# A decoder layer on Trainium2: second layer written out with new engine shares, expert results added in memory, early gathers, front reordered

## The chip, the cores and the metric

The program runs on one core of one Trainium2 chip. A core has TensorE (matrix products; its weight loads are counted apart as PEld), VectorE (DVE), ScalarE (ACT), GpSimd (POOL) and SyncE (SP, here an issuer of transfers), each with its own instruction queue, which the program writes directly and ties together with semaphores. The metric is device time in microseconds (us), the median of three runs.

## What is computed

1024 tokens (16 batches of 64) of width 512 pass three sublayers. Cut to what matters:

```
x = x + xattn(layernorm(x), ctx, mask)     # 16 heads, 512 context rows per batch
x = x + attn(layernorm(x))                 # the "second layer"
x = x + experts(layernorm(x))              # 8 experts, top 2

# attn, with V = its input and cumsum along the 64 positions of a batch:
K    = exp(V Wk1 + bk1)
S    = cumsum(K * V) / (cumsum(K) + 1e-6)
Q    = sigmoid(V Wq1 + bq1);   O_ar = S * Q
E    = V - shift(O_ar)         # shift: the row of the position before
K2   = sigmoid(0.02 / sqrt(512) * (shift(V) Wk2 + bk2))
O_ma = cumsum(K2 * E) * Q2     # Q2: a scaled, shifted Q
out  = (O_ar + O_ma) Wproj + bproj

# experts: softmax of the router's logits, the best two per token, softmax of these two
out  = sum over the two of share * ((silu(x Wgate) * (x Wup)) Wdown)
```

## The kernel before

Products are made in three passes: each operand is split in a high part and a rest (`hi`, `lo`), and `split_matmul` (L1286 to L1288) issues hi·hi, lo·hi and hi·lo. The high part is a ScalarE copy, the rest a VectorE subtraction (L812).

*Front* (to about 50 us). The input is normalised and transposed, and eight products `proj` make the queries, four blocks of columns for each half of the tokens. ScalarE evicts each into `qT` (`query_out`, L591). For batch 0 it also spreads the queries into `qbd_hi` (`queries(0, 0)`, eight copies of 32x256, L583) and makes `ctx_hi` from the context's two halves (`context`). In before the order after the fourth eviction is: fourth weight, the eight `qbd_hi` copies, eviction 4, the two context copies, evictions 5 to 7. The attention over 16 batches follows and is not touched.

*Second layer* (613 to 781 us). Four steps `g` of 256 tokens each, each in two units `u` of 512 columns; two tiles `t` of 128 tokens per step. `steps` runs step 0, a loop over steps 1 and 2, and step 3. Per unit there are three products (`unit_products`: keys, queries, keys2; 24 starts of 256 columns each, 144 for the two units of a step), ScalarE's `gates` (L699, `key_exp`, `query_tanh`, `key2_tanh`), GpSimd's `key_times_value` (L487) and VectorE's chain. The chain is `chain_front` (scan `key_sum` L1009, plus 1e-6 L1011, reciprocal L1013), `chain_middle` (scan L1019, product `state` L1021) and `chain_back` (L1030 to L1045, ending in `mixed_out`). ScalarE's `mixed_high` makes `o_hi` (L708), VectorE's `mixed_rest` `o_lo` (L1050). Each link counts up the semaphore `links`, `LINKS` per unit. When both units of a step are done, TensorE projects them (`second_output`, 24 starts of 512 columns into `swap0` and `swap1`), VectorE adds the result to `resid` (L1059), takes statistics (L1065, L1069), GpSimd makes `rstd3` (L478, L480), VectorE normalises (`xn3_now`, L1075), TensorE transposes it (`normed_turned`, L1449), ScalarE copies it out (`x3T`, L714), and sixteen small products give the router's logits (`router_logits`, L1456, copied by ScalarE at L719). GpSimd adds the bias `bproj_row` to `resid` (L505) and copies `xn3_now` to `xn3` (L495), which SyncE stores to `normed_rows`. For the next step VectorE makes `xn2` (`second_normed`, L989), TensorE transposes it (`turned2`, L1416, into the banks of `keys10` and `queries10`), ScalarE copies it out twice (`x2T_hi`, `x2T`, L684 and L685) and VectorE takes the rest `x2T_lo` (L812). The order on each engine is written out by hand in its `step(g)`.

*Routing* (781 to 805 us). A chain of small VectorE and TensorE operations (L1145 to L1213) yields `token_of` (the rows that each tile of 128 slots gathers), `result_of` (where it stores) and `share`. The signal `routed` is given when both index tables are made.

*Expert stage* (805 to 1149 us). 19 of the tiles hold slots here. For tile `t` GpSimd gathers rows of `normed_rows` into `xg` (`tokens`, L521), and after VectorE's copy `y_sb` (L1231) stores it to a scratch tensor `results` (`result`, L527), one row for each token and choice; row 0 takes the unused slots. The gather for tile `t + 1` is issued in tile `t`.

*End.* After the last store SyncE loads `results` back (L381, eight loads), VectorE blends the two rows of each token into `resid` with their shares (L1279, sixteen), and SyncE stores `out` (L385).

## Time and profile before

| what | us |
|---|---|
| median of 3 runs (1173.74 to 1174.91) | 1174.48 |
| profiled execution | 1175.64 |
| its span | 1173.9 |
| TensorE busy in it | 1067.7 |
| VectorE busy | 904.1 |
| ScalarE busy | 590.8 |
| GpSimd busy | 172.7 |

The profiled execution is 1.74 us longer than its span, which is what lies around it, and 1.16 us longer than the median. Busy times are sums over stages with different limits; which engine sets the pace is read from each stage by itself. In a row of windows a stretch of the span is followed by its length, then by busy us and the count of instructions of TensorE, its weight loads, VectorE, ScalarE and GpSimd, then the clock that TensorE was granted (1.00 is 2.4 GHz), the share of the transfer engines and GB/s. A bracket behind a row of a timeline holds the idle time of the engine before it and what ended it. Buffer numbers are left out of the names.

### The profile page before, as it was taken

The numbers are of one execution on the slowest core, as the hardware profiler recorded it, in microseconds if no ns is written. First come the engines' busy times: TensorE is split into PE (matmuls) and PEld (weight loads), VectorE is DVE, ScalarE is ACT, GpSimd is POOL, SyncE is SP. The second block draws the span as 40 slices with busy tenths as digits, with TensorE's granted clock in tenths as the row PEclk, the third lists the DMA queues.
The fourth block names the chain that finished last, engine by engine and source line by source line (L and its number), as shares of the span: only waits on it lengthen the run. The fifth ranks groups of instructions, "written<-read, shape, count | busy, mean of one in ns | idle before, by whom it ended". The sixth has DMA issues, their size and how long they took to land.

```text
span 1173.9 us, 18092 instructions
## 1 busy us (share of the span) xinstructions
PE 1067.7 (91%) x5462; PEld 905.2 (77%) x5463; DVE 904.1 (77%) x1714; ACT 590.8 (50%) x1092; POOL 172.7 (15%) x181
## 2 busy tenths in 40 slices
PE   4999999999999999999968788856999999999991
PEld 3788888888888888888857688745888888888880
DVE  5599899898989989898977989956367665665644
ACT  3577666677766667766643222232245543443420
POOL 4511001111101111100103322301011110110110
PEclk9999999999999999999988888967999999999996
DMA  5210111110111111011012200236056554354106
GB/s 224 90 37 10 46 45 45 45 45 5 40 45 45 45 45 40 5 45 45 1 73 81 72 1 0 94 122 242 19 211 226 190 205 170 136 212 172 36 26 225
DMA packets 19443, 101.39 MB, mean 86 GB/s; under 512 B 3344, under 2 KB 3344, under 8 KB 12240
## 3 DMA queue, kind: packets, MB, share of 16 engines
q1 hardware_dynamic: 16288, 90.74, 21.4%
q0 software_dynamic: 3120, 10.23, 2.6%
q8 instruction: 17, 0.28, 0.1%
q14 instruction: 18, 0.15, 0.0%
HBM read 91.78 MB, written 9.18 MB: 86 GB/s over the span
## 4 chain that ended last, share of the span: by engine, by line
PE 74%; DVE 14%; issue 4%; ACT 4%; DMA 2%; POOL 0%; DVEq 0%; ACTq 0%; SPq 0%; POOLq 0%
PE proj L1286 10%; PE proj L1288 10%; PE proj L1287 10%; PE turn L1398 3%; PE gate L1286 3%; PE gate L1287 3%; PE gate L1288 3%; PE up L1288 3%; PE up L1286 3%; PE up L1287 3%; PE y_ps L1286 3%; PE y_ps L1288 3%; PE y_ps L1287 3%; PE mix L1342 3%; PE score L1388 2%
## 5 line engine op out<-in xcount | busy, mean ns | idle before, releaser
L812 DVE TENSOR_TENSOR w_lo<-w_raw,w_hi 128x2048 fp32r<-128x2048 f32 x48 | 108.4, 2289 | 44.2 <-ACT w_hi L746 38.9
L653 ACT ACTIVATE keys<-proj 64x512 fp32r<-64x512 f32 x128 | 76.0, 594 | 103.4 <-PE proj L1288 101.7
L422 POOL TENSOR_TENSOR qbd_lo<-qT,qbd_hi 32x256 fp32r<-32x256 f32 x64 | 48.8, 762 | 479.5 <-PE score L1389 458.6
L746 ACT ACTIVATE w_hi<-w_raw 128x2048 fp32r<-128x2048 f32 x48 | 90.0, 1909 | 48.2 <-PE y_ps L1288 29.3
L781 ACT ACTIVATE gate_tanh<-gate 128x512 f32<-128x512 f32 x38 | 22.8, 601 | 168.0 <-PE up L1288 168.0
L1286 PE MATMUL proj<-ctx_hi,wk_hi 128*128 128x512 f32 x256 | 101.6, 397 | 1.8 <-issue 0.8
L1286 PE MATMUL proj<-wv_hi,ctx_hi 128*128 128x512 f32 x256 | 102.7, 401 | 0.0
L1287 PE MATMUL proj<-wv_lo,ctx_hi 128*128 128x512 f32 x256 | 100.2, 391 | 0.0
L1288 PE MATMUL proj<-wv_hi,ctx_lo 128*128 128x512 f32 x256 | 100.1, 391 | 0.0
L912 DVE CUSTOM_DVE_ANT_0 soft<-score,mask_add 128x512 f32<-128x512 f32 x128 | 85.9, 688 | 18.3 <-issue 13.9
L1287 PE MATMUL proj<-ctx_lo,wk_hi 128*128 128x512 f32 x256 | 100.0, 391 | 0.0
L1288 PE MATMUL proj<-ctx_hi,wk_lo 128*128 128x512 f32 x256 | 99.9, 390 | 0.0
L658 ACT ACTIVATE soft<-soft,neg_max 128x512 f32<-128x512 f32 x128 | 92.2, 724 | 13.1 <-DVE neg_max L912 12.1
L812 DVE TENSOR_TENSOR keys<-proj,keys 64x512 fp32r<-64x512 f32 x128 | 88.2, 689 | 8.1 <-ACT keys L653 5.1
L662 ACT ACTIVATE pt_both<-turn 128x512 fp32r<-128x512 f32 x128 | 72.8, 595 | 37.2 <-PE turn L1398 36.8
L812 DVE TENSOR_TENSOR pt_both<-turn,pt_both 128x512 fp32r<-128x512 f32 x128 | 86.1, 682 | 3.0 <-ACT pt_both L662 2.0
L1219 DVE SCALAR_TENSOR_TENSOR silu<-gate_tanh,gate 128x512 f32<-128x512 f32 x38 | 26.1, 687 | 80.3 <-ACT gate_tanh L781 79.5
L1342 PE MATMUL mix<-pt_both,v_both 128*128 128x256 f32 x512 | 73.7, 290 | 2.2 <-DVE aT L947 2.2
L924 DVE TENSOR_SCALAR soft<-soft,row_inv 128x512 f32<-128x512 f32 x128 | 69.5, 543 | 4.5
L1342 PEld LDWEIGHTS mix<-pt_both,v_both 128*128 128x128 f32 x512 | 67.0, 191 | 7.7 <-DVE aT L947 2.4
L1398 PE MATMUL turn<-ident,soft 128*128 128x128 f32 x512 | 69.7, 274 | 0.0
L1398 PEld LDWEIGHTS turn<-ident,soft 128*128 128x128 f32 x512 | 60.8, 141 | 8.6 <-issue 0.2
(251 smaller groups left out, 2750.4 us busy)
## 6 DMA issues: line engine op xcount, KB each, us to landing
w_raw<-in_gate_up SPq DMA_DIRECT2D x16, 2048.0 KB, 7.8
ctx_raw<-in_ctxT SPq DMA_DIRECT2D x16, 1024.0 KB, 4.8
w_raw<-in_down SPq DMA_DIRECT2D x16, 1024.0 KB, 4.8
mask_raw<-in_mask SPq DMA_DIRECT2D x32, 128.0 KB, 2.5
w_raw<-results SPq DMA_DIRECT2D x8, 512.0 KB, 8.4
resid<-in_x SPq DMA_DIRECT2D x2, 1024.0 KB, 7.8
l_raw<-in_wk SPq DMA_DIRECT2D x2, 1024.0 KB, 6.0
normed_rows<-xn SPq DMA_DIRECT2D x8, 256.0 KB, 6.5
```

The source lines that it names most:

```text
L653: nc.scalar.activation(keys[own, j, half, :], proj[u % 2][own, :], ACT.Copy).then_inc(kv_hi, 1)
L658: nc.scalar.activation(probs[:, j % 4, :], scores[:, j % 2, :], ACT.Exp, bias=neg_max[:, j:j + 1], scale=-1.0, accum_out=row_sum[:, j:j + ...
L662: nc.scalar.activation(pt_both[:, 0, j, :, :], turn[j % 2][:, :].rearrange("p (c n) -> p c n", c=C), ACT.Copy).then_inc(pt_hi_done, 1)
L746: nc.scalar.activation(hi, raw, ACT.Copy).then_inc(piece_hi[n], 1)
L812: return nc.vector.tensor_tensor(out_lo, whole, hi.bitcast(F32), ALU.subtract)
L912: nc.vector.tensor_tensor_reduce(out=scores[:, j % 2, :], in0=score[j % 2][:, :], in1=mask_add[:, :], scale=-SCALE, scalar=3e38, op0=ALU.a ...
L924: nc.vector.tensor_scalar(probs[:, j % 4, :], probs[:, j % 4, :], row_inv[:, j:j + 1], None, ALU.mult).then_inc(p_done, 1)
L1286: pe.matmul(out_, l_hi, r_hi, start=first, stop=False)
L1287: pe.matmul(out_, l_hi, r_lo, start=False, stop=False)
L1288: return pe.matmul(out_, l_lo, r_hi, start=False, stop=last)
L1342: last = pe.matmul(mix[k % 2][:, 256 * n:256 * n + 256], v_both[:, kt, m, :, :].rearrange("p l n -> p (l n)"), pt_both[:, :, m, kt, :], st ...
L1398: last = pe.transpose(turn[j % 2][:, P * kt:P * kt + P], probs[:, j % 4, P * kt:P * kt + P], ident[:, :])
```

## The change

*Front.* `queries` takes a list of heads. The order after the fourth weight is now: eviction 4, the two context copies, eviction 5, four `qbd_hi` copies, eviction 6, the other four, eviction 7.

*Second layer.* All steps are written out, and the work is dealt out anew:
- `second_normed` and the normalisation for the experts (`third_normed`) go from VectorE to ScalarE, in two passes each (subtract the mean, then scale), from `minus_mean2` and `minus_mean3`, which GpSimd makes. `third_normed` writes `xn3` itself, so GpSimd's copy goes.
- The 1e-6 is added by ScalarE (`key_sum_eps`), so `LINKS` falls from 11 to 10.
- The bias `bproj` enters as two rows (high part and rest) times a row of ones, in TensorE's accumulation (`bproj_rows`, two starts of 512 columns per tile); GpSimd's addition goes.
- `x2T_hi` and `x2T_lo` have two buffers, and step 1 is transposed into `swap`, so TensorE makes the products of the next step's first unit within this step. `key_value` and `mixed_out` have one buffer now instead of two.
- The order on every engine is new. Among it: VectorE's `second_output` stands between `chain_middle` and `chain_back`; ScalarE's `mixed_high(g, 1)` stands behind `router_logits(g - 1)`.
- SyncE stores each tile of `resid` to `out` (`residual_row`) as soon as the second layer has made it.

*Expert results.* `results` goes. GpSimd's `result` stores with an add in memory directly into `out`, at row `added_to`, and waits for the store before (`y_stored`). The indices of unused slots lie past the end and are dropped. The share of each slot is gathered (`share_slots`, one number per partition) from `share_rows`, which GpSimd stores once, and VectorE scales `y_sb` with it in place of the copy. The loads back, the blends and the last stores go. Before the first adding store stands a wait for all rows of `resid` (`rows_kept`).

*Early gathers.* The gathers of tiles 0 and 1 are issued at once, and tile `t` issues that of `t + 2`.

The diff, cut to its core. Buffers and banks:

```diff
-LINKS = 11
+LINKS = 10
...
-            x2T_hi, x2T_lo = sbb("x2T_hi", [P, C, STEP], F32R), sbb("x2T_lo", [P, C, STEP], F32R)
+            x2T_hi, x2T_lo = ([sbb(f"x2T_{part}{n}", [P, C, STEP], F32R) for n in range(2)] for part in ("hi", "lo"))
...
+            def turn2(g, t):
+                return swap[t] if g == 1 else (keys1[0], queries1[0])[t]
```

SyncE:

```diff
+            def residual_row(i):
+                sp.wait_ge(l2_done, i + 1)
+                sp.dma_start(out[P * i:P * i + P, :], resid[:, i, :]).then_inc(rows_kept, 16)
...
-            for i in range(NT):
-                first = 1 + TOP * P * i
-                sp.dma_start(back[i], results[first:first + TOP * P, :].rearrange("(p k) d -> p k d", k=TOP)
-                             ).then_inc(back_in[i], 16)
-            for i in range(NT):
-                sp.wait_ge(blended, TOP * i + TOP)
-                sp.dma_start(out[P * i:P * i + P, :], resid[:, i, :]).then_inc(stored, 16)
```

GpSimd:

```diff
+            def share_slots(t, par):
+                if t >= 2:
+                    pool.wait_ge(y_out, t - 1)
+                nc.gpsimd.indirect_dma_start(
+                    out=slot_share[par][:, :], out_offset=None, in_=share_rows[:, :],
+                    in_offset=bass.IndirectOffsetOnAxis(ap=share_of[:, t:t + 1], axis=0)).then_inc(share_in[par], 16)
...
             def result(t, par):
                 pool.wait_ge(y_out, t + 1)
+                if t >= 1:
+                    pool.wait_ge(y_stored, 16 * t)
                 nc.gpsimd.indirect_dma_start(
-                    out=results[:, :], out_offset=bass.IndirectOffsetOnAxis(ap=result_of[:, t:t + 1], axis=0),
-                    in_=y_sb[par][:, :], in_offset=None).then_inc(y_stored, 16)
+                    out=out[:, :], out_offset=bass.IndirectOffsetOnAxis(ap=added_to[:, t:t + 1], axis=0),
+                    in_=y_sb[par][:, :], in_offset=None, bounds_check=TOK - 1, oob_is_err=False,
+                    compute_op=ALU.add).then_inc(y_stored, 16)
...
             def tile(t):
-                if t >= 1:
-                    pool.wait_ge(xgt_mm, t)
-                tokens(t + 1, 1 - t % 2)
+                if t + 2 <= SLOT_TILES:
+                    pool.wait_ge(xgt_mm, t + 1)
+                    tokens(t + 2, t % 2)
+                if t == 0:
+                    pool.wait_ge(places_made, 1)
+                    pool.wait_ge(share_kept, 16)
+                    pool.wait_ge(rows_kept, 16 * NT)
+                share_slots(t, t % 2)
                 if t >= 1:
                     result(t - 1, 1 - t % 2)
```

ScalarE:

```diff
-            act.wait_ge(zeros_made, 5)
-            act.wait_ge(q_out, 4)
-            queries(0, 0)
             query_out(4)
             for half in range(2):
                 context(0, half)
-            for n in range(5, 8):
-                query_out(n)
+            query_out(5)
+            act.wait_ge(zeros_made, 5)
+            act.wait_ge(q_out, 4)
+            queries(0, 0, range(2))
+            query_out(6)
+            queries(0, 0, range(2, 4))
+            query_out(7)
...
+            def third_normed(g, t):
+                i = g * 2 + t
+                act.wait_ge(mean3_done, g + 1)
+                act.wait_ge(rstd3_done, g + 1)
+                nc.scalar.activation(xn3[:, i, :], resid[:, i, :], ACT.Identity, bias=minus_mean3[:, t:t + 1]).then_inc(xn3_centred, 1)
+                act.wait_ge(xn3_centred, i + 1)
+                nc.scalar.activation(xn3[:, i, :], xn3[:, i, :], ACT.Copy, scale=rstd3[:, t:t + 1]).then_inc(xn3_done, 1)
+            def key_sum_eps(g, u):
+                n = g * 2 + u
+                act.wait_ge(eps_made, 1)
+                act.wait_ge(links, n * LINKS + 1)
+                nc.scalar.activation(key_sum[:, :], key_sum[:, :], ACT.Identity, bias=key_eps[:, 0:1]).then_inc(eps_added, 1)
...
+            for g in range(1, STEPS):
+                key_sum_eps(g, 0)
+                if g < STEPS - 1:
+                    for t in range(2):
+                        turned2(g + 1, t)
+                    if g < STEPS - 2:
+                        for t in range(2):
+                            second_normed(g + 2, t)
+                gate(g, 1, 0)
+                gate(g, 1, 1)
+                mixed_high(g, 0)
+                gate(g, 1, 2)
+                third_normed(g - 1, 0)
+                key_sum_eps(g, 1)
+                third_normed(g - 1, 1)
+                if g < STEPS - 1:
+                    for k in range(3):
+                        gate(g + 1, 0, k)
+                normed_turned(g - 1)
+                router_logits(g - 1)
+                mixed_high(g, 1)
```

VectorE:

```diff
+            for g in range(1, STEPS):
+                key_scan(g, 0)
+                mixed_rest(g - 1, 1)
                 chain_middle(g, 0)
+                second_output(g - 1)
                 chain_back(g, 0)
+                dve.wait_ge(l2_done, g * 2)
+                third_stats(g - 1)
+                dve.wait_ge(bn3, g * 2)
+                third_means(g - 1)
+                if g < STEPS - 1:
                     for t in range(2):
                         turned2(g + 1, t)
+                key_scan(g, 1)
+                mixed_rest(g, 0)
                 chain_middle(g, 1)
                 chain_back(g, 1)
...
-                nc.vector.tensor_copy(y_sb[par][:, :], y_ps[:, :]).then_inc(y_out, 1)
+                dve.wait_ge(share_in[par], (t + 2 - par) * 8)
+                nc.vector.tensor_scalar(y_sb[par][:, :], y_ps[:, :], slot_share[par][:, :], None, ALU.mult).then_inc(y_out, 1)
```

TensorE:

```diff
+            def bproj_rows(t):
+                pe.wait_ge(bproj_split, 3)
+                pe.matmul(swap[t][:, :], ones_r[:, :], bproj_hi[:, :], start=True, stop=False)
+                pe.matmul(swap[t][:, :], ones_r[:, :], bproj_lo[:, :], start=False, stop=False)
...
+            for g in range(1, STEPS):
+                second_output(g - 1)
+                if g < STEPS - 1:
+                    for t in range(2):
+                        turned2(g + 1, t)
+                unit_products(g, 1)
+                if g < STEPS - 1:
+                    unit_products(g + 1, 0)
+                normed_turned(g - 1)
+                router_logits(g - 1)
```

The order on VectorE in the middle of the second layer shows where the projection is read and how far `o_lo` stands from it. Before, in the loop's step, behind the `mixed_out` of the step's first unit (rows named ISA are register and wait instructions):

```order
L1059 TENSOR_TENSOR resid<-swap0,resid 128x512
L1059 ISA
L1059 TENSOR_TENSOR resid<-swap1,resid 128x512
L986 ISA
L989 ISA x2
L989 TENSOR_SCALAR xn2<-resid,meanvar2,rstd2 128x512
L989 ISA x2
L989 TENSOR_SCALAR xn2<-resid,meanvar2,rstd2 128x512
L1065 BN_STATS stats3<-resid 128x6 x2
L1050 SCALAR_TENSOR_TENSOR o_lo<-mixed_out0,o_hi 128x512
L1069 BN_AGGR meanvar3<-stats3 128x2 x2
L1075 TENSOR_SCALAR xn3_now<-resid,meanvar3,rstd3 128x512 x2
```

And after, at the start of a step, behind the `mixed_out` of the step before:

```order
L1054 SCALAR_TENSOR_TENSOR key_sum<-carry,key_exp0 128x512
L1095 SCALAR_TENSOR_TENSOR o_lo<-mixed_out,o_hi 128x512
L1060 SCALAR_TENSOR_TENSOR value_sum<-carry,key_value 128x512
L1062 RECIPROCAL key_inv<-key_sum 128x512
L1064 TENSOR_TENSOR state<-value_sum,key_inv 128x512
L1103 TENSOR_TENSOR resid<-swap0,resid 128x512
L1103 TENSOR_TENSOR resid<-swap1,resid 128x512
L1073 SCALAR_TENSOR_TENSOR o_ar2<-query_tanh0,state 128x512
```

The read of `swap` has moved from behind the whole chain of the unit to three operations behind the `o_lo` that the projection waits for, and both normalisations have left the queue.

The order on ScalarE at the turn from one step to the next shows what `o_hi` stands behind. Before, in the last step:

```order
L699 ACTIVATE key_exp1<-keys11,bk1_col 128x256 x2
L699 ACTIVATE query_tanh1<-queries11,bq1_col 128x256 x2
L699 ACTIVATE key2_tanh1<-keys21,bk2_col 128x256 x2
L714 ACTIVATE x3T<-swap0 128x512
L714 ACTIVATE x3T<-swap1 128x512
L719 ACTIVATE logits<-swap0 128x8
L719 ACTIVATE logits<-swap1 128x8
L708 ACTIVATE o_hi<-mixed_out1 128x512
```

And after, in a middle step:

```order
L711 ACTIVATE xn3<-xn3,rstd3 128x512
L717 ACTIVATE key_sum<-key_sum,key_eps 128x512
L709 ACTIVATE xn3<-resid,minus_mean3 128x512
L711 ACTIVATE xn3<-xn3,rstd3 128x512
L729 ACTIVATE key_exp0<-keys10,bk1_col 128x256 x2
L729 ACTIVATE query_tanh0<-queries10,bq1_col 128x256 x2
L729 ACTIVATE key2_tanh0<-keys20,bk2_col 128x256 x2
L744 ACTIVATE x3T<-swap0 128x512
L744 ACTIVATE x3T<-swap1 128x512
L749 ACTIVATE logits<-swap0 128x8
L749 ACTIVATE logits<-swap1 128x8
L738 ACTIVATE o_hi<-mixed_out 128x512
```

The gates ahead of the router's copies are now those of the next step's first unit, and four normalising passes and a pass for the 1e-6 stand in the same queue.

GpSimd's transfers at the start of the expert stage, before:

```order
L521 DMA xg0<-normed_rows,token_of 128x512
L521 DMA xg1<-normed_rows,token_of 128x512
L521 DMA xg0<-normed_rows,token_of 128x512
L527 DMA results<-y_sb0,result_of 2049x512
L521 DMA xg1<-normed_rows,token_of 128x512
L527 DMA results<-y_sb1,result_of 2049x512
```

And after:

```order
L504 DMA xg0<-normed_rows,token_of 128x512
L528 DMA share_rows<-share 128x16
L504 DMA xg1<-normed_rows,token_of 128x512
L504 DMA xg0<-normed_rows,token_of 128x512
L511 DMA slot_share0<-share_rows,share_of 128x1
L504 DMA xg1<-normed_rows,token_of 128x512
L511 DMA slot_share1<-share_rows,share_of 128x1
L519 DMA out<-y_sb0,added_to 1024x512
```

Each gather of rows now stands one store earlier, a gather of shares has come in ahead of each store, and the stores go to `out`.

## Rows read from the trace of the kernel before

**Rows 1.** Windows: stretch, length, busy PE, PEld, DVE, ACT, POOL; PEclk, DMA, GB/s

```profile
613.30:781.30 168.00, 133.96 (x812) 125.20 (x812) 140.91 (x155) 50.20 (x98) 47.43 (x49) 0.81 0.18 65
...
805.00:1149.30 344.30, 340.83 (x1596) 282.19 (x1596) 202.50 (x197) 129.73 (x137) 43.82 (x35) 0.99 0.43 154
1149.30:1173.90 24.60, 0.00 (x0) 0.00 (x0) 12.71 (x17) 0.00 (x0) 1.08 (x2) 0.58 0.73 267
```

**Rows 2.** Timeline of ScalarE, then TensorE, front: start, duration, operation [idle before <-releaser]

```profile
39.23 3.47 ACT L583 ACTIVATE qbd_hi<-qT 32x256 fp32r<-32x256 f32 x8
42.73 0.69 ACT L591 ACTIVATE qT<-proj,bq_col 128x512 f32<-128x512 f32 x1
...
49.28 0.69 ACT L591 ACTIVATE qT<-proj,bq_col 128x512 f32<-128x512 f32 x1 [2.03 <-PE proj L1288]
...
43.56 0.47 PE L1286 MATMUL proj<-v_both,pt_both 128*128 128x512 f32 x1 [1.32 <-ACT qT L591]
```

**Rows 3.** VectorE by line, second layer: operation, busy us, mean ns, idle before

```profile
L1013 DVE RECIPROCAL key_inv<-key_sum 128x512 f32<-128x512 f32 x8 | 26.8, 3353 | 0.3
...
L1011 DVE TENSOR_SCALAR key_sum<-key_sum 128x512 f32<-128x512 f32 x8 | 6.6, 822 | 0.3
L989 DVE TENSOR_SCALAR xn<-resid,meanvar,rstd 128x512 f32<-128x512 f32 (+1 forms) x8 | 5.9, 783 | 0.8 <-DVE resid L1059 0.8
L1075 DVE TENSOR_SCALAR xn_now<-resid,meanvar,rstd 128x512 f32 (+1 forms) x8 | 5.8, 762 | 3.3 <-POOL rstd L480 3.3
```

**Rows 4.** Timeline of VectorE, second layer, at the turns of its loop

```profile
665.29 0.69 DVE L1050 SCALAR_TENSOR_TENSOR o_lo<-mixed_out,o_hi 128x512 fp32r<-128x512 f32 x1 [0.70 <-ACT o_hi L708]
...
684.66 1.93 DVE L1075 TENSOR_SCALAR xn_now<-resid,meanvar,rstd 128x512 f32 x2 [1.10 <-POOL rstd L480]
...
700.98 0.69 DVE L1050 SCALAR_TENSOR_TENSOR o_lo<-mixed_out,o_hi 128x512 fp32r<-128x512 f32 x1 [0.70 <-ACT o_hi L708]
...
736.66 0.69 DVE L1050 SCALAR_TENSOR_TENSOR o_lo<-mixed_out,o_hi 128x512 fp32r<-128x512 f32 x1 [0.70 <-ACT o_hi L708]
...
767.22 0.69 DVE L1050 SCALAR_TENSOR_TENSOR o_lo<-mixed_out,o_hi 128x512 fp32r<-128x512 f32 x1 [0.70 <-ACT o_hi L708]
```

**Rows 5.** Windows, second layer, cut where TensorE's clock changes

```profile
666.00:672.00 6.00, 5.96 (x14) 4.70 (x15) 5.91 (x4) 1.45 (x4) 4.71 (x3) 0.51 0.00 0
...
699.00:718.70 19.70, 19.70 (x144) 18.74 (x143) 17.98 (x21) 5.24 (x12) 4.75 (x3) 1.00 0.00 0
...
729.00:733.40 4.40, 4.30 (x20) 4.30 (x21) 4.03 (x7) 0.00 (x0) 0.00 (x0) 0.51 0.00 0
```

**Rows 6.** Groups by line and shape, second layer: TensorE, then ScalarE

```profile
L1456 PE MATMUL swap<-router_sb,x3T 128*128 128x8 f32 x64 | 12.4, 332 | 0.0
L1449 PE MATMUL swap<-ident,xn_now 128*128 128x128 f32 x32 | 7.0, 391 | 15.0 <-DVE xn_now L1075 15.0
...
L708 ACT ACTIVATE o_hi<-mixed_out 128x512 fp32r<-128x512 f32 x8 | 5.1, 632 | 61.0 <-DVE mixed_out L1045 61.0
```

**Rows 7.** Stores, then gathers, of the expert stage: issue ns min/median/max; landing

```profile
L527 POOL DMA_INDIRECT results<-y_sb,result_of x19: 984/990/1012, 841.2 to 1150.3; - x19
...
DMA to landing us min/median/max: 2.7/2.8/3.7
...
L521 POOL DMA_INDIRECT xg<-normed_rows,token_of x20: 941/976/3059, 796.8 to 1126.0; - x20
...
DMA to landing us min/median/max: 3.2/4.3/9.3
```

**Rows 8.** Timeline of the end: VectorE, GpSimd, SyncE's queue, VectorE

```profile
1149.33 0.69 DVE L1231 COPY y_sb<-y_ps 128x512 f32<-128x512 f32 x1 [3.21 <-PE y_ps L1288]
...
1150.30 0.98 POOL L527 DMA_INDIRECT results<-y_sb,result_of  x1 [6.92 <-DVE y_sb L1231]
...
1153.22 4.47 SPq L381 DMA_DIRECT2D w_raw<-results  x8
...
1161.31 9.75 DVE L1279 SCALAR_TENSOR_TENSOR resid<-w_raw,share,resid 128x512 f32<-128x512 f32 x12 [1.35 <-DMA w_raw<-results]
```

386 lines of the change are left out of this document (183 added, 203 removed).

## The prediction

> **What bounds the kernel now.** I read the windows by stage first, then the waits and the timeline of the second layer, and the timeline of the end. [rows 1] splits the span in the three parts that the change touches. In the expert stage TensorE is busy for 340.83 of 344.30 us at full clock: nothing that shortens another engine's work there can show. In the second layer (168.00 us) TensorE has 133.96 us of busy time but at a mean granted clock of 0.81, while VectorE has 140.91 us: VectorE carries that stage. In the last 24.60 us TensorE does nothing at all: that stretch is a chain of transfers and VectorE work behind the last expert tile.
>
> [rows 4] shows how VectorE paces the second layer. One turn of the loop is the distance from one `o_lo` after a 0.70 us wait for ScalarE to the next such row: 700.98 - 665.29 = 35.69 us. Inside it VectorE waits only twice, 0.70 us for `o_hi` and 1.10 us for GpSimd's `rstd`. The last turn (736.66 to 767.22) has no next step to prepare. [rows 5] shows the other thing to watch: each time TensorE comes back from a pause in this layer it runs at the lower of its two levels (1.2 GHz, a granted clock of 0.51) for 6.00 or 4.40 us, and in between at 2.4 GHz (1.00). Now that costs nothing, because VectorE is behind anyway.
>
> **The change part by part.** All terms are set against the profiled execution, 1175.64 us, of which the span is 1173.9; the median of the three runs is 1174.48, so 1.16 is taken off at the end.
>
> *Front.* The seventh product of the queries waits 1.32 us for ScalarE [rows 2], whose eviction at 42.73 stands behind eight small `qbd_hi` copies of 3.47 us together. The change puts the evictions and the two context copies ahead and deals the eight copies out in fours between the evictions. The 1.32 us wait goes, the 0.47 us restart matmul goes back to about half, and the last eviction (49.28) moves up by the same amount, and with it the first product of the attention: 1.5 us. The GpSimd subtractions that follow the eight copies start later, but their reader stands two products behind the start. Bounds: 0 if the context's data were late, 1.8 if the hop is shorter too. The attention loop behind it is bound by TensorE and passes the shift on.
>
> *Second layer, what VectorE loses.* Eight normalisations `xn2` (5.9 us) and eight `xn3_now` (5.8) go to ScalarE as two passes each, eight additions of 1e-6 (6.6) go to ScalarE as one pass each [rows 3]. Per turn that is a quarter of 18.3, so 4.6 us; the 1.10 and 0.70 us waits have other work in them now. VectorE's own floor for a turn is 35.69 - 4.6 - 1.8 = 29.3 us. GpSimd loses its eight bias additions and eight copies, TensorE gets four bias rows of 512 columns per turn in exchange.
>
> *Second layer, what takes the place.* In the new order VectorE reads the projection (`resid<-swap`) directly after `state`: a scan, the 3.35 us reciprocal [rows 3] and a product, some 5.3 us, behind the `o_lo` that lets TensorE begin it, where it used to come only after the whole half chain. TensorE begins cold. At full clock [rows 5] has 144 starts in 19.70 us, 24 of them 512 columns wide and 120 of them 256: 0.117 us for 256 columns, 0.235 for 512. At the lower clock 14 starts of 512 take 6.00 us, 0.43 each. With about 5 us cold (between 4.40 and 6.00) the 28 matmuls take 5 + 16.4 x 0.235 = 8.9 us, so VectorE stands still for some 3 us there: the floor becomes about 32.3.
>
> TensorE's own line gives the same figure. From `o_lo`: projection 8.9; eight transposes of the next step, 1.0 (half of a quarter of the 7.0 us in [rows 6], as these run warm); 144 products of 256 columns, 16.9; the first transposes of `xn3`, ScalarE's copy of them, 0.6 each; sixteen router starts 2.5 (a quarter of 12.4 us is 3.1 at mostly the lower clock, warm about 1.9); the logits copy 0.2. That is 30.7. Then comes the new coupling: ScalarE's `o_hi` of this turn is queued behind that logits copy, 0.63 [rows 6], and VectorE's `o_lo` needs 0.69 more. 32.1 us. So a turn takes about 32.3 instead of 35.69: 3.4 saved, in two turns 6.8.
>
> The start of the layer: VectorE loses two `xn2` and two additions (a quarter of 5.9 and of 6.6 in [rows 3], 3.1 us) and a 0.70 us wait, but the third weight's copy on ScalarE is now queued behind four two-pass normalisations and comes some 2 us later by the time it is needed: 2 us saved (bounds 0 and 4). The last turn was 767.22 - 736.66 = 30.56 us long and had no such stall; with it, and with what leaves VectorE, I get 31.2: 0.6 lost. After it, ScalarE makes the last `xn3` in two passes for each of two tiles (0.69 with a bias, as in [rows 2], and about 0.6) where VectorE took under 1 us for both: 2.6 - 0.9, half of it beside TensorE's transposes, 0.8 lost. Sum for the layer: 6.8 + 2 - 0.6 - 0.8 = 7.4 saved. Bounds: 0 (the stalls eat all) and 16 (TensorE stays warm: the projection 6.6 and router 1.9, a turn at VectorE's 29.3, 6.4 twice; a start of 4; the last turn level; 0.8 lost).
>
> *Routing.* One copy more stands ahead of `routed`, and its followers only ahead of work that waits for the first gather: 0.2 lost. The two gathers ahead hide nothing: TensorE is already at 340.83 of 344.30.
>
> *Expert stage.* Per tile GpSimd issues one gather of 128 shares more, and its store now adds in memory and waits for the store before. Issue and landing of a plain store take 2.8 us, of a gather 4.3 [rows 7]; the stores stand (1150.3 - 841.2)/18 = 17.2 us apart. The scaling by the share replaces a copy of the same size. 0.
>
> *End.* Now: last `y_sb` copy 1149.33, store 1150.30, eight loads from 1153.22, sixteen blends to 1171.06, last rows stored, 1173.9 [rows 8]. All of it behind the store goes; the rows without the expert part are written to `out` during the layer. What stays is the store, now adding. No row has its price. From below the plain store, 2.8; from above a store plus a gather, as memory is read first, 7.1. I take 4.5, nearer to the store, because the 0.99 us of issue is paid once: 1150.30 + 4.5 + 0.1 = 1154.9, 19.0 saved (16.4 to 20.7). The Trainium skill's page "DMA: Bandwidth & Descriptors", section "Anatomy of one DMA", puts about 2.0 us of every such transfer down to waiting for memory to confirm, plus its bytes; an estimate from it is 2.6 for the plain store, where the row has 2.8, and 4.6 with a second trip for the read, which would make the sum 0.1 us longer.
>
> Sum: 1.5 + 7.4 - 0.2 + 19.0 = 27.7; 1175.64 - 27.7 = 1147.9; less 1.16, **1146.7 us**.
>
> **The rivals.**
> A. *TensorE stays at 2.4 GHz through the layer.* For: the new order has it run ahead by one half step, so its pauses get shorter. Against: transposes and router starts with waits between them still stand ahead of each projection, and [rows 5] has a cold restart after just that. Layer 16 instead of 7.4: 1138.
> B. *The work moved off VectorE was not the bound; the new coupling is.* If the cold stretch is 6 us, the router takes its 3.1 and the two-pass normalisations on ScalarE delay its `o_hi`, a turn is back at 35 and the layer saves nothing: 1154.
> C. *Slower.* The adding stores are a chain of 19, each waiting for the one before, and VectorE's next `y_sb` waits for that chain. Up to about 16.2 us per store (17.2 less copy and hop) the chain is hidden; beyond it each microsecond counts 18 times, and the saved 28 us are gone at 17.8 us per store. At 20 us the time is 1146.7 + 18 x 3.8 = 1215. For: nothing here has the price of an adding store, and weight loads run beside it. Against: the two nearest rows are 2.8 and 4.3. The same page of the Trainium skill, section "Rules for kernel authors", has it that an accumulating DMA must not run beside another access of the same bytes and that the earlier one is to be waited for; this kernel's new wait is that rule, so the chain can't be loosened.
>
> **How the numbers follow.** Forecast 0.58 (own range 1142 to 1151), A 0.20, B 0.17, C 0.05. The range for 8 in 10 reaches to A's time less a little and over B's: 1137 to 1155. About 0.2% (2.3 us) is what a measurement of this kernel can tell from no change. The forecast, A and B all lie below that, C mostly above: faster 0.95, same 0.01, slower 0.04.
>
> **What would show it.** Right: the span ends 4 to 6 us behind the last `y_sb`, with one GpSimd issue in between; `resid<-swap` shows a wait of 2 to 4 us for TensorE in each of three turns; `o_lo` to `o_lo` is 32 to 33 us; the window behind each projection's start has a clock near 0.5; the first attention product starts near 48.5. Wrong: a turn of 29 to 30 with the clock at 1.00 (A), a turn over 34 (B), `y_sb` waiting for the store (C), or a landing over 7 us.

## The result and the profile after

The changed kernel takes 1159.22 us (median of 4 runs, 1158.51 to 1161.05), the kernel before 1174.66 in the same comparison: a ratio of 0.9873 [0.986, 0.9887]. That is 15.4 us faster. 1146.7 was predicted, in a range of 1137 to 1155, so the direction came true and the size did not: little more than half of the expected gain is there. The profiled execution took 1159.13 us, its span is 1157.2 against 1173.9.

First, the windows of the three stages, of the changed kernel (columns as in [rows 1]):

```profile
612.90:777.80 164.90, 132.99 (x828) 117.40 (x828) 124.30 (x132) 75.52 (x136) 29.43 (x38) 0.85 0.21 77
797.30:1144.30 347.00, 341.83 (x1600) 282.68 (x1600) 205.25 (x200) 130.30 (x138) 94.73 (x56) 0.99 0.48 154
1144.30:1157.20 12.90, 0.00 (x0) 0.00 (x0) 0.74 (x1) 0.00 (x0) 1.58 (x1) 0.63 0.14 17
```

The second layer is 164.90 us long where it was 168.00 [rows 1], though VectorE lost 16.6 us of busy work there (140.91 to 124.30). VectorE now stands still for 40.6 us of it, before for 27.1. The stretch behind the last `y_sb` is 12.90 us where it was 24.60. It was expected at 5.6.

To place the gain, take the same events in both timelines: those in [rows 4], [rows 7] and [rows 8], their like in the fences below, and two that are in none of these, the last `aT_lo` (the end of the attention) and the first routing operation. Here they are from VectorE's timeline of the kernel before

```profile
614.64 1.14 DVE L953 SCALAR_TENSOR_TENSOR aT_lo<-aT,bv_col,aT_hi 128x128 fp32r<-128x128 f32 x4 [1.34 <-ACT aT_hi L630]
...
781.36 0.22 DVE L1148 TENSOR_REDUCE top<-logits 128x8 f32<-128x64 f32 x1 [4.78 <-ACT logits L719]
```

and of the changed kernel:

```profile
612.87 1.14 DVE L1012 SCALAR_TENSOR_TENSOR aT_lo<-aT,bv_col,aT_hi 128x128 fp32r<-128x128 f32 x4 [1.34 <-ACT aT_hi L635]
...
777.82 0.22 DVE L1177 TENSOR_REDUCE top<-logits 128x8 f32<-128x64 f32 x1 [8.80 <-ACT logits L749]
```

| stretch | predicted saving | measured | from |
|---|---|---|---|
| front and attention, to the last `aT_lo` | 1.5 | 1.8 | 614.64 - 612.87 |
| start of the layer, to the first `o_lo` of a turn | 2.0 | 0.2 | 665.29 - 663.32, less 1.77 |
| two turns | 6.8 | 4.7 | 71.37 - 66.70 |
| last turn | -0.6 | -0.6 | 30.56 - 31.16 |
| end of the layer, to the first routing operation | -0.8 | -2.5 | 14.14 - 16.64 |
| routing, to the first gather | -0.2 | -0.3 | 15.42 - 15.69 |
| expert stage, to the last `y_sb` | 0 | 1.8 | 352.55 - 350.78 |
| end | 19.0 | 11.7 | 24.6 - 12.9 |
| sum | 27.7 | 16.7 | 1173.9 - 1157.2 |

The largest miss is the end, 7.3 us. Here VectorE and GpSimd at the end of the changed kernel, from the timeline:

```profile
1144.29 0.75 DVE L1266 TENSOR_SCALAR y_sb<-y_ps,slot_share 128x512 f32<-128x512 f32 x1 [3.30 <-PE y_ps L1316]
...
1145.88 1.58 POOL L519 DMA_INDIRECT out<-y_sb,added_to  x1 [6.36 <-DVE y_sb L1266]
```

The store is issued at 1145.88 and nothing is busy behind it. How long such a store takes to land is told by the lines of its source line (issue ns min/median/max, then landing in us):

```profile
L519 POOL DMA_INDIRECT out<-y_sb,added_to x19: 1578/1626/3667, 836.5 to 1145.9; - x19
...
DMA to landing us min/median/max: 3.7/4.9/7.0
```

So the last store has landed by about 1150.7 (1145.88 + 4.8, which is what this one took): the price of 4.5 was nearly right. Yet the span ends at 1157.2. What lies between is in no busy row, because the program's own closing instructions are the sequencer's. They have a line too, that of the block (L55); the changed kernel's GpSimd (columns: durations in ns, then first and last start):

```profile
L55 POOLq DRAIN  x1: 4975/4975/4975, 1152.0 to 1152.0; - x1
```

and the same line of the kernel before:

```profile
L55 POOLq DRAIN  x1: 3259/3259/3259, 1154.5 to 1154.5; - x1
```

GpSimd, when its part of the program is over, drains. This took 4.98 us from 1152.0 on, and the kernel ends 0.2 us behind it. Before, the same drain took 3.26 us from 1154.5 on, and the loads back, the blends and the last stores ran on for 16 us behind its end, so it cost nothing.

Next the turns of the second layer, from VectorE's timeline, the rows that answer to [rows 4]:

```profile
663.32 0.67 DVE L1095 SCALAR_TENSOR_TENSOR o_lo<-mixed_out,o_hi 128x512 fp32r<-128x512 f32 x1
...
670.37 0.69 DVE L1103 TENSOR_TENSOR resid<-swap,resid 128x512 f32<-128x512 f32 x1 [1.28 <-PE swap L1316]
674.00 0.69 DVE L1103 TENSOR_TENSOR resid<-swap,resid 128x512 f32<-128x512 f32 x1 [2.94 <-PE swap L1316]
...
685.04 1.22 DVE L1060 TENSOR_TENSOR_SCAN value_sum<-carry,key_value 128x512 f32<-128x512 f32 x1 [1.23 <-POOL key_value L487]
...
696.48 0.67 DVE L1095 SCALAR_TENSOR_TENSOR o_lo<-mixed_out,o_hi 128x512 fp32r<-128x512 f32 x1
...
730.02 0.66 DVE L1095 SCALAR_TENSOR_TENSOR o_lo<-mixed_out,o_hi 128x512 fp32r<-128x512 f32 x1
...
761.18 0.69 DVE L1095 SCALAR_TENSOR_TENSOR o_lo<-mixed_out,o_hi 128x512 fp32r<-128x512 f32 x1 [0.69 <-ACT o_hi L738]
765.28 0.69 DVE L1103 TENSOR_TENSOR resid<-swap,resid 128x512 f32<-128x512 f32 x1 [3.42 <-PE swap L1316]
```

A turn is 33.16 and 33.54 us (35.69 before), the last one 31.16. VectorE's waits in the first are 1.28 and 2.94 for the projection, 1.23 for GpSimd's `key_value` and 0.15 more: 5.6. Without them a turn would be 27.6. The windows from `o_lo` to the second read of each projection show TensorE's clock:

```profile
663.30:674.00 10.70, 9.91 (x30) 7.03 (x31) 6.45 (x6) 0.72 (x1) 0.00 (x0) 0.70 0.00 0
696.50:707.50 11.00, 10.25 (x30) 7.11 (x31) 6.41 (x6) 0.72 (x1) 0.00 (x0) 0.69 0.01 1
730.00:739.60 9.60, 8.81 (x30) 6.34 (x31) 6.45 (x6) 0.72 (x1) 0.00 (x0) 0.82 0.00 0
```

The mean clock is 0.70 and 0.69 in the first two, so more than half of the stretch lies at the lower of the two levels (0.50), and from `o_lo` to the second read it is 10.7, 11.0 and 9.6 us. Counted from the end of `o_lo` to the start of the second read, the projection takes 10.0 us in the first turn and 10.4 in the second (707.53 - 697.15); what is left of these turns, without `o_lo` itself, is 22.5 us both times.

### The profile page after: what moved, and what is told of

It is laid out like the page before. It is cut to its first block, busy times and chain, and to the rows that moved or that the text cites. A ratio compares the mean times of both kernels' runs of the same rounds, so it can differ in the third digit from the quotient of the medians.

```text
span 1157.2 us, 18069 instructions
## 1 busy us (share of the span) xinstructions
PE 1066.0 (92%) x5478; PEld 896.7 (77%) x5479; DVE 875.8 (76%) x1679; ACT 617.7 (53%) x1134; POOL 201.8 (17%) x192
## 4 chain that ended last, share of the span: by engine, by line
PE 82%; DVE 8%; ACT 4%; issue 3%; DMA 1%; POOL 0%; DVEq 0%; ACTq 0%; POOLq 0%
PE proj L1314 11%; PE proj L1316 10%; PE proj L1315 10%; PE turn L1426 3%; PE gate L1314 3%; PE gate L1316 3%; PE gate L1315 3%; PE up L1314 3%; PE up L1316 3%; PE up L1315 3%; PE y_ps L1314 3%; PE y_ps L1316 3%; PE y_ps L1315 3%; PE mix L1370 3%; PE score L1416 2%
## 5 line engine op out<-in xcount | busy, mean ns | idle before, releaser
L758 ACT ACTIVATE w_hi<-w_raw 128x2048 fp32r<-128x2048 f32 x48 | 90.0, 1910 | 51.5 <-PE y_ps L1316 32.1
L519 POOL DMA_INDIRECT out<-y_sb,added_to x19 | 45.0, 2370 | 231.1 <-DVE y_sb L1266 231.1
```

The lines of the kernel that those rows point to most:

```text
L758: nc.scalar.activation(hi, raw, ACT.Copy).then_inc(piece_hi[n], 1)
```

## The experiments

Each is an edit of the changed kernel (1159.22 us). The interval is that of its ratio to the kernel before; the stages are read from its trace. Where TensorE's clock falls differs by some us from run to run even of the same code, and a stage can move 1 to 2 us with it, so single stages and whole times are both given. The last turn and the end of the layer move most: 31.1 and 16.7 us in five traces of the same code (31.16 and 16.64 in the changed kernel's own), but 32.7 and 18.7 in two others (the old way back and the late `wp_lo`, below). The mean clock of the last projection is 0.91 in the changed kernel's trace and 0.53 in that of the old way back. The medians of the kernel before, taken beside the experiments, are 1173.94 to 1174.75 us, its single times 1170.2 to 1176.6, so a difference of 2 us between two whole times is not safe by itself.

### The end: who waits for the last store

```diff
+            sp.wait_ge(routed, 1)
+            tiles = sp.value_load(used_tiles[0:1, 0:1], min_val=TOP * TOK // P, max_val=SLOT_TILES)
+            for t in range(TOP * TOK // P, SLOT_TILES + 1):
+                with sp.If(tiles == t):
+                    sp.wait_ge(y_stored, 16 * t)
...
-                pool.wait_ge(y_stored, 16 * t + 16)
```

> The changed kernel, but SyncE, not GpSimd, waits for the last adding store; GpSimd goes to its closing drain as soon as it has issued that store. In the changed kernel the last y_sb ends at 1145.04, the store lands at 1150.71, GpSimd's drain then takes 4.98 us and the span ends at 1157.2. Theory D (the drain is GpSimd's own work and does not need the store to have landed): it now runs beside the store, the span ends about 3 us earlier, time about 1156 instead of 1159.2. Theory L (the drain starts to count only when GpSimd's transfers have landed): nothing gained, 1159. Theory S (the adding store itself is what takes long, my first price was too low): nothing gained either, and the landing would be over 7 us, while the trace of the changed kernel already has 4.83.

1157.00 us, 0.9865 [0.9835, 0.9896]. The timeline of VectorE and GpSimd, and the closing instructions:

```profile
1145.76 0.75 DVE L1270 TENSOR_SCALAR y_sb<-y_ps,slot_share 128x512 f32<-128x512 f32 x1 [3.30 <-PE y_ps L1320]
...
1147.35 1.58 POOL L524 DMA_INDIRECT out<-y_sb,added_to  x1 [6.37 <-DVE y_sb L1270]
```

```profile
L55 POOLq DRAIN  x1: 6214/6214/6214, 1148.4 to 1148.4; - x1
L55 SPq DRAIN  x1: 13/13/13, 1152.9 to 1152.9; - x1
```

From the last `y_sb` (1145.76) to the end of the span (1154.82) it is 9.1 us, 3.9 less than in the changed kernel. The drain starts at 1148.4, some 1.1 us behind the start of the issue and well ahead of the landing at 1152.1, and is longer (6.21); but it is over 7.3 us behind the start of the issue, where in the changed kernel that was 11.1. Of the 1.24 us that it is longer, 0.56 lie beside the issue, which runs until 1148.93; the rest stays open. Theory D holds; L falls, and S with it, since the store still lands 4.7 us behind the start of its issue. The interval on the whole time overlaps that of the changed kernel, though the single times (1156.59 to 1157.15) do not; the stage is what shows the gain.

### The end: the old way back

The adding store, `share_slots`, `residual_row` and the three index operations are taken out, and `results`, the loads back and the blends put in again, as in the minus lines of the diff above.

```diff
-                    out=out[:, :], out_offset=bass.IndirectOffsetOnAxis(ap=added_to[:, t:t + 1], axis=0),
-                    in_=y_sb[par][:, :], in_offset=None, bounds_check=TOK - 1, oob_is_err=False,
-                    compute_op=ALU.add).then_inc(y_stored, 16)
+                    out=results[:, :], out_offset=bass.IndirectOffsetOnAxis(ap=result_of[:, t:t + 1], axis=0),
+                    in_=y_sb[par][:, :], in_offset=None).then_inc(y_stored, 16)
```

> The changed kernel with the expert results stored, loaded back and blended as before: second layer, front and early gathers stay new. By the two traces the end (last y_sb to the end of the span) is 24.57 us before and 12.91 after, so 11.7 us come back: 1170.9. If the gain of 1.8 us between the first gather and the first y_sb hangs on the three small index operations that the adding store put ahead of VectorE's w_lo, it goes too: 1172.7. If the early gathers made that gain: 1170.9. If the adding stores cost something in the expert stage that the end then had to pay back, less than 11 us come back: under 1170.

1171.02 us, 0.998 [0.9964, 0.9995]: 11.8 us more than the changed kernel, close to the 11.7 of the two traces. In part this is luck. In this run's own trace the last `y_sb` starts at 1146.35 and the span ends at 1170.2, so the end is 23.9 us, 10.9 more than in the changed kernel; the last turn and the end of the layer, which the edit leaves alone, are 3.6 us longer in it, and the stages before them 1.5 shorter. So the new end is worth some 11 to 12 us, and the rest of the change, by the interval, 0.6 to 4.2. The first gather's issue takes 3.05 us again, and from this gather to the first `y_sb` it is 42.2 us, where the changed kernel has 41.4 and the kernel before 43.4. GpSimd's drain takes 3.34 us here, as in the kernel before (3.26).

### The price of adding

The same store without the add (`out` then holds the last part stored in each row).

```diff
-                    in_=y_sb[par][:, :], in_offset=None, bounds_check=TOK - 1, oob_is_err=False,
-                    compute_op=ALU.add).then_inc(y_stored, 16)
+                    in_=y_sb[par][:, :], in_offset=None, bounds_check=TOK - 1, oob_is_err=False).then_inc(y_stored, 16)
```

> The changed kernel, but its stores into out do not add (out then holds the last stored expert's part only, without residual and without sums). Landing was 4.9 us with the add, 2.8 for the plain store of the kernel before; issue 1.63 against 0.99. If the add is the difference: landing 2.8 and issue 1.0 again, and the end of the span 2 to 2.6 us shorter, 1157. If the bounds check makes the issue longer: issue stays at 1.6, landing about 3.5. If GpSimd's closing drain (4.98 us here, 3.26 before) hangs on the kind of store, it goes back to about 3.3 as well: 1155.

1157.18 us, 0.9856 [0.984, 0.9871]. Issue and landing, then the drain:

```profile
L519 POOL DMA_INDIRECT out<-y_sb,added_to x19: 1006/1017/3070, 836.6 to 1146.0; - x19
...
DMA to landing us min/median/max: 2.6/2.8/4.8
```

```profile
L55 POOLq DRAIN  x1: 4975/4975/4975, 1150.0 to 1150.0; - x1
```

The add costs 0.6 us of issue and 2.1 of landing; the bounds check shows in neither (the kernel before has 0.99 and 2.8 without it). The issue starts 0.8 us behind the end of `y_sb` here too, and 0.28 in the kernel before and with the old way back, which have neither the bounds check nor the wait for the store before; which of the two costs the 0.56 us was not separated. The drain is 4.975 us to the nanosecond as with the add: it does not hang on whether the store adds. What GpSimd does in it stays open.

### The layer: where the wait at the projection comes from

First, both edits that would let VectorE run on: the read behind `chain_back`, and ScalarE's `o_hi` ahead of the router's copies.

```diff
                 chain_middle(g, 0)
-                second_output(g - 1)
                 chain_back(g, 0)
+                second_output(g - 1)
...
+                mixed_high(g, 1)
                 normed_turned(g - 1)
                 router_logits(g - 1)
-                mixed_high(g, 1)
```

> The changed kernel, but VectorE reads the projection (second_output) behind chain_back, as before, and ScalarE makes o_hi of the second unit ahead of the router's two copies. In the changed kernel VectorE waits 4.2 and 4.6 us for the projection in the first two turns, and 3.2 in the third, and a turn is 33.2 and 33.5 us. Theory V (the stall set by the new place of the read is the turn's price): VectorE's waits go, a turn falls to TensorE's own line of 31 to 32 us; 1.5 us in each of two turns and 1 in the last: about 4 us, 1155. If TensorE also stays at full clock, because it no longer pauses, a turn is 28 to 29: 10 us, 1149. Theory T (TensorE's chain through transposes, router and projection sets the turn already): less than 1 us, 1158.5 to 1159.2.

1176.18 us, 1.0019 [1.0004, 1.0034]: as slow as before the change. The turns are 33.2, 36.8 and 34.0 us, and from the last `o_lo` to the routing it takes 24.6 us where it took 16.6. ScalarE's timeline, at the first turn and in the last step, and TensorE's (the last row) show the place:

```profile
697.42 0.63 ACT L738 ACTIVATE o_hi<-mixed_out 128x512 fp32r<-128x512 f32 x1 [2.42 <-DVE mixed_out L1090]
697.96 1.07 ACT L744 ACTIVATE x3T<-swap 128x512 f32<-128x512 f32 x2
...
768.51 0.63 ACT L738 ACTIVATE o_hi<-mixed_out 128x512 fp32r<-128x512 f32 x1 [7.72 <-DVE mixed_out L1090]
...
769.68 3.58 PE L1498 MATMUL swap<-router_sb,x3T 128*128 128x8 f32 x16 [7.71 <-ACT x3T L744]
```

`o_hi` waits 2.42 us for `mixed_out` and holds both router copies behind it, and with them TensorE's router and the next projection. In the last step this wait is 7.72 us: TensorE stands still for 7.71, and the last projection is read 12.1 us behind its `o_lo`, where it was 4.1. Since two things were changed at once, the first of them was run alone:

```diff
                 chain_middle(g, 0)
-                second_output(g - 1)
                 chain_back(g, 0)
+                second_output(g - 1)
```

> The changed kernel, but VectorE reads the projection behind chain_back; ScalarE's order is left as it is in the changed kernel (the run with both came to 1176). Theory T (TensorE's line from the projection to the next o_hi sets the turn; the wait at the read is only where VectorE shows it): VectorE's 4.2 and 4.6 us at the read go and come back as waits for key_exp, o_hi and key_sum in the same turn, which stays at 33 to 34 us: 1158 to 1161; then the slow run is ScalarE's doing, whose o_hi held back the router's copies. Theory V (the place of the read costs the turn): turns of 31 to 32, time 1155 to 1156. Theory N (the later statistics push the normalisation and the router back): turns over 35, time over 1164, and both edits share the blame.

1159.37 us, 0.9868 [0.9853, 0.9883], turns of 33.2, 33.6 and 30.8: nothing changed. VectorE's timeline, first turn:

```profile
665.28 0.67 DVE L1095 SCALAR_TENSOR_TENSOR o_lo<-mixed_out,o_hi 128x512 fp32r<-128x512 f32 x1
...
675.90 1.28 DVE L1103 TENSOR_TENSOR resid<-swap,resid 128x512 f32<-128x512 f32 x2
...
681.98 1.22 DVE L1054 TENSOR_TENSOR_SCAN key_sum<-carry,key_exp 128x512 f32<-128x512 f32 x1 [2.02 <-ACT key_exp L729]
684.07 0.78 DVE L1095 SCALAR_TENSOR_TENSOR o_lo<-mixed_out,o_hi 128x512 fp32r<-128x512 f32 x1 [0.86 <-ACT o_hi L738]
...
688.41 3.35 DVE L1062 RECIPROCAL key_inv<-key_sum 128x512 f32<-128x512 f32 x1 [2.43 <-ACT key_sum L717]
...
698.48 0.67 DVE L1095 SCALAR_TENSOR_TENSOR o_lo<-mixed_out,o_hi 128x512 fp32r<-128x512 f32 x1
```

The projection is there when it is read (675.90, no wait), and the waits of 5.6 us come back as 2.02 for `key_exp`, 0.86 for `o_hi` and 2.43 for the addition of 1e-6 on ScalarE, 5.3 together. So theory T: the wait at the read is only where VectorE shows that TensorE's line sets the turn; and the loss of the run with both edits was ScalarE's order, on top of the late read.

### The layer: the wait for key_value

```diff
                     key_times_value(g, u)
+                    if g and u:
+                        third_norm(g - 1)
...
-                    if g and u == 0:
-                        third_norm(g - 1)
```

> The changed kernel, but GpSimd makes key_value of a step's second unit ahead of the three small operations of third_norm. In the changed kernel VectorE's scan value_sum waits 1.23 us for key_value in each of the two middle steps, and 2.11 in the last, and the reciprocal 0.15 more. Theory G (this new wait is on the path): VectorE saves 1.2 us in each middle step and 2 in the last, o_lo to o_lo falls from 33.2 and 33.5 to 32 and 32.3, time about 1155. Rival T (TensorE and the o_hi behind the router's logits set the turn): the wait goes, the turn stays at 33, time 1159; VectorE then waits as long for o_hi or the gates.

1163.58 us, 0.992 [0.9895, 0.9945], slower than the changed kernel. VectorE's rows in the second half of the first turn and in the last turn:

```profile
686.16 3.35 DVE L1062 RECIPROCAL key_inv<-key_sum 128x512 f32<-128x512 f32 x1 [1.08 <-ACT key_sum L717]
...
754.90 3.35 DVE L1062 RECIPROCAL key_inv<-key_sum 128x512 f32<-128x512 f32 x1 [2.72 <-ACT key_sum L717]
...
764.61 0.69 DVE L1095 SCALAR_TENSOR_TENSOR o_lo<-mixed_out,o_hi 128x512 fp32r<-128x512 f32 x1 [0.69 <-ACT o_hi L738]
```

The wait of 1.23 us for `key_value` is gone and 1.08 for ScalarE's addition of 1e-6 stands in its place; in the last turn that wait is 2.72, and the turn is 34.2 us long instead of 31.2. So rival T for the middle turns (33.1 and 34.2 us): without the wait they are no shorter. Of the 3.0 us in the last turn, 1.4 are its projection at the lower clock (10.4 us instead of 9.0), which other traces have without this edit; the other 1.6 are measured, their cause is not: by the order, GpSimd's normalisation now stands behind a product that waits for ScalarE.

### The layer: TensorE's clock

Idle products fill TensorE's pauses (into a bank that nobody reads any more at that time).

```diff
+            def filler(n, count):
+                pe.wait_ge(l2_act, n)
+                pe.wait_ge(l2_hi, 4)
+                for _ in range(count):
+                    pe.matmul(keys1[1][:, :], wp_hi[:, 0, 0:P], wp_hi[:, 1, :], start=True, stop=True)
...
+                    if t == 0 and g < STEPS - 1:
+                        filler((g * 2 + 3) * 3 + 1, 2)
...
+            filler(4, 36)
             for g in range(1, STEPS):
                 second_output(g - 1)
...
                 router_logits(g - 1)
+                if g < STEPS - 1:
+                    filler(g * 6 + 4, 7)
```

> The changed kernel, but TensorE makes idle products of 512 columns (their result is never read) where it pauses in the second layer: 36 ahead of the first projection, and in the two middle steps 2 between the transposes and the router and 7 ahead of the next projection. In the changed kernel the projections of the three turns took 9.9, 10.0 and 8.9 us, since TensorE came back at a granted clock of 0.50; 28 starts of 512 columns at full clock are 6.6. Theory C (the pauses cost the clock and the clock costs the turn): the projections take 6.6 to 7, VectorE's wait for them falls by 3 us each, a turn is about 30, and the time falls by 6 to 9 us, to 1150 to 1153. Rival R (the small router products and the waits between them lower the clock whatever stands beside them): the projections still take 9 to 10 us, time 1159 or a little over. Rival O (the clock rises, but another chain has the turn): projections 7 us, turn still over 32.5.

1156.15 us, 0.9853 [0.9828, 0.9878]. The windows from `o_lo` to the second read of the projection, as above for the changed kernel:

```profile
664.70:673.20 8.50, 8.50 (x36) 6.02 (x35) 6.35 (x7) 0.72 (x1) 0.00 (x0) 1.00 0.00 0
695.90:705.60 9.70, 9.70 (x36) 6.65 (x36) 6.45 (x5) 0.67 (x2) 0.00 (x0) 0.87 0.00 0
728.40:736.60 8.20, 8.20 (x35) 5.77 (x34) 6.36 (x5) 0.63 (x1) 0.00 (x0) 1.00 0.01 2
```

They are 8.5, 9.7 and 8.2 us long instead of 10.7, 11.0 and 9.6, at a clock of 1.00, 0.87 and 1.00 instead of 0.70, 0.69 and 0.82. The turns are 31.3, 32.5 and 29.7 us: 4.4 saved in all; 3.1 of it are in the whole time, as the start of the layer is 1.0 us and its end 0.9 us longer in this trace, both within what the same code varies by. Theory C in kind: doing more work made the layer shorter, because the pauses cost the clock. Its size was expected too high (6 to 9): at full clock VectorE still waits 2.12 us for the first projection and 1.4 for `key_value` and 1e-6, by its timeline.

### The start of the layer: a scan that is held

In the changed kernel the timelines of VectorE and, below, GpSimd show this in the first step:

```profile
641.85 1.66 DVE L1080 SCALAR_TENSOR_TENSOR key_err<-key_tanh,err 128x504 f32<-128x504 f32 x1
643.54 5.52 DVE L1083 TENSOR_TENSOR_SCAN value_sum<-carry,key_err 128x512 f32<-128x512 f32 x1
...
641.51 1.47 POOL L487 TENSOR_TENSOR key_value<-key_exp,x2T 128x512 f32<-128x512 f32 x1 [10.17 <-ACT key_exp L729]
642.93 5.05 POOL L497 TENSOR_TENSOR wp_lo<-l_raw,wp_hi 128x2048 fp32r<-128x2048 f32 x1
```

The scan `err_sum` (the second row, written into `value_sum`) takes 1.23 us elsewhere, and `key_err` (the first) 0.68. Here the scan ends at 649.06, 1.1 us behind the end of `wp_lo` at 647.98: it stood still until GpSimd was through. `key_err` began ahead of `wp_lo` and beside `key_value`, which ends at 642.98, so its 1.0 us more go with `key_value` and not with `wp_lo`. `wp_lo` was moved to where the reciprocal of the next unit runs:

```diff
                         pool.wait_ge(l2_hi, 4)
+                        pool.wait_ge(links, LINKS + 2)
```

> The changed kernel, but GpSimd starts wp_lo (5.05 us) only when VectorE's reciprocal of the first step's second unit starts. In the changed kernel key_err took 1.66 and the scan err_sum 5.52 us beside wp_lo, against 0.68 and 1.22 elsewhere, and the scan ended 1.1 us after wp_lo did. Theory H (a scan is held while GpSimd streams a product of that kind, a reciprocal is not): the 5.3 us go, some 1.5 us come back as state and o_ar wait for the rest of wp_lo: about 3.8 us saved, 1155.4. Rival (the start is set by TensorE's products and ScalarE's weights, the held scan only fills a wait): less than 1 us, 1159.

1160.91 us, 0.9893 [0.9861, 0.9926]. VectorE, then GpSimd:

```profile
644.66 1.23 DVE L1084 TENSOR_TENSOR_SCAN value_sum<-carry,key_err 128x512 f32<-128x512 f32 x1
...
651.40 3.35 DVE L1063 RECIPROCAL key_inv<-key_sum 128x512 f32<-128x512 f32 x1 [0.32 <-ACT key_sum L718]
654.79 1.61 DVE L1065 TENSOR_TENSOR state<-value_sum,key_inv 128x512 f32<-128x512 f32 x1
656.50 1.60 DVE L1074 SCALAR_TENSOR_TENSOR o_ar<-query_tanh,state 128x512 f32<-128x512 f32 x1
...
651.23 4.62 POOL L498 TENSOR_TENSOR wp_lo<-l_raw,wp_hi 128x2048 fp32r<-128x2048 f32 x1 [4.26 <-DVE value_sum L1061]
```

The scan is back at 1.23 us, and the reciprocal keeps its 3.35 beside 4.62 us of `wp_lo`; but `state` takes 1.61 now, beside the rest of `wp_lo`, and `o_ar` 1.60, beside the `key_value` behind it (655.81 to 657.55). From the first `key_sum` to the turn's `o_lo` it is 27.8 us instead of 29.9, where the other traces of the same code have 29.8 to 29.9. So theory H holds for the hold, at 2.1 us instead of 3.8. The whole time shows none of it: in this trace the first `key_sum` starts 2.1 us later, ahead of anything the edit touches, and the last turn and the end of the layer are the longer ones.

### The expert stage: the first gather

In the changed kernel VectorE's first `w_lo` and GpSimd's first gather start together:

```profile
793.53 4.51 DVE L871 TENSOR_TENSOR w_lo<-w_raw,w_hi 128x2048 fp32r<-128x2048 f32 x2
...
793.51 1.26 POOL L504 DMA_INDIRECT xg<-normed_rows,token_of  x1 [23.32 <-DVE result_f L1238]
```

With the three small index operations moved behind `w_lo`

```diff
             piece_rest(0, 0, None)
+            dve.wait_ge(routed, 1)
+            link(nc.vector.tensor_scalar(unused[:, :], result_f[:, :], 0.0, float(TOP * TOK), ALU.is_equal, ALU.mult))
+            link(nc.vector.tensor_scalar(share_of[:, :], result_f[:, :], -1.0, 0.0, ALU.add, ALU.max))
+            nc.vector.tensor_tensor(added_to[:, :], unused[:, :], token_f[:, :], ALU.add).then_inc(places_made, 1)
             gathered_turned(0, 0)
```

> The changed kernel, but the three small index operations (unused, share_of, added_to) stand behind VectorE's first w_lo, so that w_lo starts about 0.6 us earlier, ahead of GpSimd's issue of the first gather, as it did before. Before, that first issue took 3.06 us (w_lo had started 0.34 us ahead of it); in the changed kernel it took 1.26 (it started 0.02 us ahead of w_lo). Theory W (VectorE's product of two operands holds GpSimd's writing of descriptors when it has the start of it): the first gather takes about 3 us again, its landing and the first expert products come 1.8 us later, time 1161. Rival (the early gathers or the new order on GpSimd made it shorter): 1.26 us still, time 1159 or a little less.

VectorE and GpSimd show:

```profile
792.34 4.49 DVE L871 TENSOR_TENSOR w_lo<-w_raw,w_hi 128x2048 fp32r<-128x2048 f32 x2
...
792.83 2.92 POOL L504 DMA_INDIRECT xg<-normed_rows,token_of  x1 [23.32 <-DVE result_f L1238]
```

`w_lo` has the start of it by 0.49 us and the issue takes 2.92 us, 1.66 more; what was left of the first of the two `w_lo` then is 1.76 (792.34 + 2.25 - 792.83). Theory W holds for the issue; of the 1.8 us that it expected behind it, half arrive. From the gather to the first `y_sb` it is 42.2 us instead of 41.4, and the time is 1159.60, 0.989 [0.9864, 0.9917], so in the whole it is worth some 0.9 us at most. What the early gathers bring was not tried by itself.

### The last normalisation, and the front

The last step's normalisation on VectorE in one pass:

```diff
-            for t in range(2):
-                third_normed(STEPS - 1, t)
...
+            dve.wait_ge(rstd3_done, STEPS)
+            for t in range(2):
+                i = (STEPS - 1) * 2 + t
+                nc.vector.tensor_scalar(xn3[:, i, :], resid[:, i, :], meanvar3[:, t, 0:1], rstd3[:, t:t + 1],
+                                        ALU.subtract, ALU.mult).then_inc(xn3_done, 1)
```

> The changed kernel, but the last step's normalisation for the experts is made by VectorE in one pass per tile, as before, not by ScalarE in two. In the changed kernel rstd is there at 770.19 and the second tile's xn3 at 773.13; VectorE took 1.00 us for both. Theory E (these passes stand on the path from the last statistics to the routing): the routing starts about 1.5 us earlier, time about 1157.7. Rival (TensorE's transposes and the router at the lower clock set the pace there): under 0.5 us.

1158.77 us, 0.9871 [0.9845, 0.9898]. From the end of `rstd` to the routing it is 5.9 us instead of 7.6, so theory E holds for its stretch; but the last projection was read 6.2 us behind `o_lo` instead of 4.1, at the lower clock, and the time is the same. The edit need not have caused that: the two traces with the longer end have the same 6.2 us without it, and against their 18.7 us from the last `o_lo` to the routing this run has 17.0.

The old order of the front:

```diff
-            query_out(4)
-            for half in range(2):
-                context(0, half)
-            query_out(5)
             act.wait_ge(zeros_made, 5)
             act.wait_ge(q_out, 4)
-            queries(0, 0, range(2))
-            query_out(6)
-            queries(0, 0, range(2, 4))
-            query_out(7)
+            queries(0, 0)
+            query_out(4)
+            for half in range(2):
+                context(0, half)
+            for n in range(5, 8):
+                query_out(n)
```

> The changed kernel with the old order in the front: eight qbd_hi copies ahead of the fourth eviction. In the changed kernel the attention's last aT_lo came 1.76 us earlier than before, and its first context product 2.6 us earlier. If the front's order made that: aT_lo 1.8 us later again, first context product at about 50, time 1161. If it came from somewhere else (the state of the clock at the start): no change, 1159.

1161.37 us, 0.989 [0.9875, 0.9905], 2.2 us more, with an interval that overlaps that of the changed kernel. The first context product starts at 49.72 instead of 47.45. The last `aT_lo` moved by 0.4 only (613.28), and in the twelve traces with the new front it lies anywhere from 612.43 to 613.90. So the front's new order brings its own first product 2.3 us forward; that this reaches the end of the attention is not shown.

### Together

The late wait on SyncE, the last normalisation on VectorE and the idle products, with these besides:

```diff
                 if g < STEPS - 1:
                     unit_products(g + 1, 0)
+                else:
+                    filler(g * 6 + 4, 10)
                 normed_turned(g - 1)
...
             for u in range(2):
+                if u:
+                    filler(STEPS * 6 - 2, 4)
                 pe.wait_ge(o_lo_done, 2 * STEPS - 1 + u)
```

> The changed kernel with three edits together: SyncE waits for the last adding store, the last normalisation on VectorE, and TensorE's idle products in the pauses of the second layer, here also 10 ahead of the last transposes of the loop and 4 between the halves of the last projection. Alone they gave, by their stages: the end 12.9 to 9.1 us, rstd to routing 7.6 to 5.9, the three turns 4.4 us in all. If they add, 10 us come off: 1149 to 1150; if the last projection also runs at full clock, some 2 more, 1147. If the turns or the routing give it back (the run with the last normalisation on VectorE lost its 1.75 us to a colder projection): 1152 to 1155.

1149.73 us (5 runs), 0.979 [0.9776, 0.9803]: 9.5 us faster than the changed kernel and 25 faster than before. The turns are 30.8, 32.5 and 29.7 us, from the last `o_lo` to the routing it is 14.0 us instead of 16.6, the end is 9.1. By the stages 3.9, 4.8 and 2.7 came off, 11.4 together. They are read from the fastest of the five executions (1146.38; the others 1149.05 to 1150.37), so the 9.5 us of the whole time are the safer figure, and they are what had been expected.

## Why the prediction was wrong

**The end, 7.3 of the 11.0 us that are missing.** The step that failed is "What stays is the store, now adding": 1150.30 + 4.5 + 0.1. The 4.5 was 0.4 short of the median landing of 4.9. The estimate from the Trainium skill's page "DMA: Bandwidth & Descriptors" (section "Anatomy of one DMA"), which puts a fixed 2.0 us on such a transfer, most of it the wait for the memory's receipt, was 4.6, and the trace agrees with it within 0.3. The 0.1 was wrong: it put what comes behind the landing at nothing. Behind the landing GpSimd passes the branches of the tiles that are not used, 1.3 us (1150.7 to 1152.0), and drains, 4.98; and the issue starts 0.84 us behind the end of `y_sb`, where before it was 0.28. These three make 6.7 of the 7.3 (1.3 + 4.98 + 0.56, less the 0.1). The sum took away a tail under which another engine's own closing work was lying, and asked what is late next of the store alone. The row was there: the line of the block in the trace of before has a drain of 3.26 us on GpSimd, where ScalarE's took 8 ns and SyncE's 13. That the drain, and not the store, ends the kernel is what the late wait on SyncE showed, with 3.9 us.

**The two turns, 2.1 us.** "With about 5 us cold" was the size that was off. The prediction counted 8.9 us for the projection; it took 10.0 and 10.4, and that is all that is missing: the rest of TensorE's line, 22.4 us by its terms, took 22.5 in both turns. (With the projection and `o_lo` these terms add up to 32.0, not 32.1.) An estimate from the windows' mean clock puts 6.4 and 6.8 us at the lower level (0.60 of 10.7, 0.62 of 11.0) in place of 5. With the idle products the projection takes 7.8 and 9.0 us and the turns less these, without `o_lo`, 22.8, so the turn follows the projection. The wait of 1.23 us for `key_value` is new as well: GpSimd's three small operations for the normalisation stand ahead of it, and the sum did not have it. It has no part in the 2.1 us, since the turns were no shorter without it. VectorE's own floor was overestimated, 29.3 against 27.6; "VectorE waits only twice" left out two short waits for its own results (0.40 and 0.17 us) in the timeline of before. That the turn is TensorE's line, and not VectorE's work, was right: the read moved back changed nothing. Rival A was right in its mechanism (the idle products show that the clock is worth 1 to 2 us in a turn), and wrong in its condition: the new order alone does not keep TensorE warm.

**The start of the layer, 1.8 us.** "2 us saved" let GpSimd's `wp_lo` stand beside VectorE's chain for nothing. It moved onto a scan, which it held for 4.3 us; `key_err` was held for 1.0 by `key_value`. Before, `wp_lo` lay beside a reciprocal for most of its time. Moved back there, it gave 2.1 us between the first `key_sum` and `o_lo`. The stretch ahead of this `key_sum` varies by 2 us between traces of the same code, so the 0.2 us that was measured for the start as a whole is no safer than that. The Trainium skill's page "SBUF — State Buffer", section "Who interferes with whom", has the rule: a VectorE operation with two inputs in SBUF and a GpSimd operation that reads SBUF take turns, and the later one is blocked until the first is through; with one such input, and outside its two-port modes, VectorE is free. The rows agree: the scan (two inputs) held until 1.1 us ahead of its end, the reciprocal (one) not.

**The end of the layer, 1.7 us.** 0.8 was counted for the two-pass normalisation; it costs 1.7 from `rstd` to the routing, as moving it back showed, and the stretch is 1.3 longer than in the kernel before (7.6 against 6.3). The rest is the last projection, read 4.1 us behind `o_lo` instead of 3.1; in the two traces with the longer end it is 6.2.

**The expert stage, 1.8 us the other way.** "0" missed an effect that works for the change here: three small operations more on VectorE let GpSimd's first gather go ahead of `w_lo`. Shown for the issue (1.26 or 2.92 us); of the 1.8 us some 0.9 go back to it. The rest is not settled: with the old way back the issue is as long as before, and yet the first `y_sb` follows the gather after 42.2 us, not 43.4; the early gathers are in that run, but this stretch also varies from 40.1 to 41.5 us in traces of the same code. Rival C's condition never came near: `y_sb` did not wait for a store once.

**What held:** the routing (-0.3 for -0.2). The front (1.8 for 1.5) and the last turn (-0.6) came out as numbers, but in part by luck: the front's gain at the end of the attention is not shown to be the new order's, and in two traces of the same code the last turn costs 2.1. Of the signs that were named ahead, one GpSimd issue in the end, a wait at each read and a lowered clock behind each projection's start came; the end of 4 to 6 us did not (12.9). The waits at the reads were 4.2, 4.6 and 3.2 us in place of 2 to 4, the turns were just over 33, and the attention's first product came at 47.45, earlier than the 48.5. B's sign, a turn over 34, did not show; but with 1.8 of the expected 7.4 us from the end of the attention to the routing the layer came out nearer to B's nothing than to the forecast.

## What to carry over

When the last stretch of a kernel is removed, list every engine's closing instructions in the old trace with their lengths, since what was hidden under the tail ends the new one; let an engine whose own drain is short (SyncE's took 13 ns) wait for the last transfer of one whose drain is long. In a loop where two engines take turns, moving one wait only moves it: find the line of work that runs through, then shorten that line, here by keeping TensorE busy through its pauses. And ask of each piece of GpSimd work that moves which VectorE operation it will now lie beside, and whether that one reads two operands.

## What the runs showed of the hardware that was not expected

GpSimd's drain at the end of the program took 4.975 us in the changed kernel and in all nine experiments that keep its end, with and without the add, 3.26 and 3.34 us in the two kernels with the old end, and 6.21 and 6.26 where SyncE waits for the last store, against 8 to 17 ns on ScalarE, SyncE and, in the changed kernel, VectorE. A scan of VectorE that meets a GpSimd operation of 5.05 us waits until it is through (5.52 instead of 1.22 us), a reciprocal does not (3.35). GpSimd's issue of a gather takes 2.92 us if VectorE's operation on two operands began first and 1.26 if not. And useless products on TensorE, 56 of them, made the kernel faster by about 3 us.
